# Routing of the second expert layer placed inside the full attention's units and beside the first slot tiles

## The diff under test

A `Late` object holds the buffers of the attention's output, of the routing and of the scattered rows, and lives from the attention's preparation to the end. The second layer has no `route` any more. Its steps are methods that act on one chunk or one group. Chunks 0 to 5 (batches 0 to 2) are projected in units 9, 11, 17, 19, 25 and 26, and their later steps follow in the next four units; groups 0 and 1 are chosen in units 15 and 30 and placed in units 16 and 31; group 0's tiles are scattered in units 17 to 24, one tile for each unit. Chunks 6 and 7, group 2's choice and the scatters of tiles 8 to 31 run beside the slot tiles. Transposes, logits, ranks and projection share one PSUM bank, and the second layer's slot tiles have one bank for transposes and one for results where they had two of each. The addition of the LayerNorm's offset to X moves to GpSimd in the attention's preparation. The normalising of the layer's input moves from VectorE to ScalarE.

```diff
+LAST_CHUNKS = (NCH - 2, NCH - 1)
+LAST_AT = {NCH - 2: 0, NCH - 1: 3}
+LAST_GROUPS = (2,)
+LAST_CHOICE, LAST_RANKS, LAST_PLACE = {2: (11, 12, 13)}, {2: 14}, {2: (15, 16, 17)}
+OUT_AT = {0: 9, 1: 11, 2: 17, 3: 19, 4: 25, 5: 26}
+CHOOSE_AT = {0: 15, 1: 30}
+PLACE_AT = {0: 16, 1: 31}
+SCATTER_AT = {17 + t: (t,) for t in range(8)}
+LAST_SCATTER = tuple(range(8, 32))
+RSTD_BEFORE = {NCH - 2: 9, NCH - 1: 15}
+SCALES_BEFORE = {NCH - 2: 14, NCH - 1: 18}
+ADD_BEFORE = {NCH - 2: 17, NCH - 1: 21}
...
 def full_prepare(...):            # gpsimd
+                pool.wait_ge(b2_set, 2)
+                for c in range(NCH):
+                    tiles = slice(TPC * c, TPC * (c + 1))
+                    pool.wait_ge(added, c + 1)
+                    nc.gpsimd.tensor_tensor(X[:, tiles, :], X[:, tiles, :], b2[:, None, :].broadcast_to([P, TPC, D]),
+                                            ALU.add).then_inc(x_shifted, 1)
...
 def full_heads(...):              # tensor, unit(u), t = 4 to 7
-                        if phase == 0:
-                            output(c, t - 4)
+                        for c in chunks(u, 0):
+                            late.output(nc, pe, bank, c, t - 4)
+                        if t == 4:
+                            for c in chunks(u, 3):
+                                late.turn(nc, pe, bank, c)
+                        if t == 6:
+                            for g in groups(PLACE_AT, u):
+                                late.ranks(nc, pe, bank, g)
+                        if t == 7:
+                            for c in chunks(u, 4):
+                                late.logits(nc, pe, bank, c)
...
-                for c in range(CPB * (B - 1), CPB * B):
-                    for j in range(TPC):
-                        output(c, j)
...
                                   # scalar, unit(u)
+                    for g in groups(PLACE_AT, u):
+                        late.first_exp(nc, act, g)
+                        late.second_exp(nc, act, g)
                     exp(u, 4)
+                    for c in chunks(u, 1):
+                        late.normalise(nc, act, c)
                     exp(u, 5)
                     if more:
                         copy_v(n)
+                    for c in chunks(u, 3):
+                        late.turn_out(nc, act, bank, c)
+                    for c in chunks(u, 2):
+                        late.norm_x(nc, act, X, c)
                     exp(u, 6)
+                    for c in chunks(u, 2):
+                        late.high(nc, act, c)
...
                                   # vector, unit(u)
+                    for c in chunks(u, 1):
+                        late.out_shift(nc, dve, c)
+                    for c in chunks(u, 2):
+                        late.shift_x(nc, dve, c)
+                    for c in chunks(u, 3):
+                        late.low(nc, dve, c)
                     if more:
                         row_maxima(n)
...
                     if n + 1 < U:
                         low(n + 1, 0)
+                    for c in chunks(u, 1):
+                        late.out_add(nc, dve, X, c)
+                        late.stats_of(nc, dve, X, c)
+                    for c in chunks(u, 0):
+                        late.out_stats(nc, dve, bank, c)
+                    for g in groups(PLACE_AT, u):
+                        for part in range(3):
+                            late.place(nc, dve, bank, g, part)
+                    for c in chunks(u, 4):
+                        late.take_logits(nc, dve, bank, c)
+                    for g in groups(CHOOSE_AT, u):
+                        for part in range(3):
+                            late.choose(nc, dve, g, part)
...
                                   # gpsimd, unit(u)
+                    for c in chunks(u, 2):
+                        late.scales(nc, pool, c)
                     if not last:
                         add_tile(pool, G, u, 1)
+                    for c in chunks(u, 1):
+                        late.out_rstd(nc, pool, c)
+                    for c in chunks(u, 3):
+                        late.add_normed(nc, pool, X, c)
+                    for t in SCATTER_AT.get(u, ()):
+                        for k in range(2):
+                            late.scatter(nc, pool, t, k)
                     if not last:
-                        for t in range(2, 4):
+                        for t in range(2, KT):
                             add_tile(pool, G, u, t)
...
 def mixture(..., late=None):
+        NB1 = 2 if late is None else 1
+        psX = [ps(f"psX{h}", [P, 2, 2, P], F16) for h in range(NB1)]
+        psY = [ps(f"psY{h}", [P, 2, D]) for h in range(NB1)]
+        bank = None if late is None else ps("bank", [P, CH])
...
                 def weights(m):   # sync
+                    if late is not None and m in GBASE:
+                        sp.wait_ge(late.placed, GBASE.index(m) + 1)
...
+                    for t in LAST_SCATTER:                     # gpsimd
+                        for c in LAST_CHUNKS:
+                            if t == RSTD_BEFORE[c]:
+                                late.out_rstd(nc, pool, c)
+                            if t == SCALES_BEFORE[c]:
+                                late.scales(nc, pool, c)
+                            if t == ADD_BEFORE[c]:
+                                late.add_normed(nc, pool, X, c)
                         for k in range(2):
+                            late.scatter(nc, pool, t, k)
...
+                def side(m):                                   # tensor; the others have their own
+                    for c in LAST_CHUNKS:
+                        at = m - LAST_AT[c]
+                        if at == -1:
+                            for j in range(TPC):
+                                late.output(nc, pe, bank, c, j)
+                        if at == 5:
+                            late.turn(nc, pe, bank, c)
+                        if at == 7:
+                            late.logits(nc, pe, bank, c)
+                    for g in LAST_GROUPS:
+                        if m == LAST_RANKS[g]:
+                            late.ranks(nc, pe, bank, g)
```

More of the change, by code:

```diff
@@ L43, with __init__ @@
 WS = 64.0
[L46 to L50, removed]
+class Plan:
+    def __init__(self, sizes, sets):
+        self.NG = len(sizes)
+        self.GROUPS = tuple((sum(sizes[:g]), n) for g, n in enumerate(sizes))
+        self.GTILES = tuple(n + NE - 1 for n in sizes)
+        self.GBASE = tuple(sum(self.GTILES[:g]) for g in range(self.NG))
+        self.SLOT_TILES = sum(self.GTILES)
+        self.MAXN = max(sizes)
+        self.MAXJ = self.MAXN // 2
+        self.SETS = sets
+PLAN1 = Plan((8, 16, 8), (1, 4, 4))
+PLAN2 = Plan((8, 16, 8), (1, 4, 4))
 CLEAR = 2
 WBLK = 2 * FF + FC
-MAXJ = max(n for _, n in GROUPS) // 2
 class Stage:
@@ L435, in _ @@
                 sp.wait_ge(zeros_set, 1)
-                for g in range(NG):
+                for g in range(len(slot_rows)):
                     rows = slot_rows[g].rearrange("(p n r) c -> p n r c", p=P, r=CLEAR)
-                    sp.dma_start(rows, zeros[:, None].broadcast_to([P, 2 * GTILES[g] // CLEAR, CLEAR, 2 * D])).then_inc(rows_cleared, 16)
-                sp.wait_ge(rows_cleared, 16 * NG)
+                    sp.dma_start(rows, zeros[:, None].broadcast_to([P, slot_rows[g].shape[0] // (P * CLEAR), CLEAR, 2 * D])).then_inc(rows_cleared, 16)
+                sp.wait_ge(rows_cleared, 16 * len(slot_rows))
             @block.gpsimd
@@ L677, in _, with experts @@
                 project(NT - 1)
-def experts(nc, X, io, scr, tag, first, out=None):
+def experts(nc, X, io, scr, tag, plan):
     with Stage(nc, tag) as st:
@@ L684, in experts @@
         XS, identh = sb("XS", [P, NT, 2, D], F16), sb("identh", [P, P], F16)
[L685 to L688, removed]
+        gate, slot, owner = sb("gate", [P, 2, NT]), sb("slot", [P, 2, NT], U32), sb("owner", [1, plan.SLOT_TILES], U32)
+        W = ExpertWeights(st)
+        route(nc, X, W, XS, identh, gate, slot, owner, io, scr, tag + "r", plan)
+        mixture(nc, X, W, XS, identh, gate, slot, owner, io, scr, tag + "m", plan)
 class ExpertWeights:
@@ L819, in store_constants, with route @@
         nc.scalar.activation(self.KBT[:], psK[0:2 * NE, P:2 * P], ACT.Copy).then_inc(self.k_out, 1)
-def route(nc, X, W, XS, identh, gate, slot, owner, io, scr, tag):
+def route(nc, X, W, XS, identh, gate, slot, owner, io, scr, tag, plan):
     with Stage(nc, tag) as st:
@@ L826, in route @@
         PAIR = 2 * TPC
-        first = W is not None
+        NG, GROUPS, GTILES, GBASE, SLOT_TILES, MAXJ = plan.NG, plan.GROUPS, plan.GTILES, plan.GBASE, plan.SLOT_TILES, plan.MAXJ
         beta = sb("beta", [P, 1])
@@ L872, in _ @@
             def _(sp):
[L873 to L891, removed]
@@ L893, in route @@
-            LOADED = (12 if first else 11) * 16
+                consts = [(identh, io["identh"]), (rank, io["rank"]), (tri, io["tri"]), (ones, io["onesh"]),
```

(118 more changed lines are left out.)

474 lines of the change are left out of this document (357 added, 117 removed).

## The program it belongs to

```python
def _L0_attn_b_ref(x, ...):          # x: LayerNorm of the stream, 4 x 1024 x 128; 8 heads of 64
    ...
    attn = jax.nn.softmax(sim, axis=-1)
    o = jnp.einsum('bhij,bjhd->bihd', attn, v)
    y = _layernorm(o @ W_out + b_out, ln_gamma, ln_beta)
    return (y + x) * RSQRT2

def _L0_ffn_ref(x, gamma, beta, Wr, br, W1, b1, W2, b2):   # 8 experts, F = 512, K = 2
    residual = x
    xn = (x - mu) * jax.lax.rsqrt(var + LN_EPS) * gamma + beta
    probs = jax.nn.softmax(xn @ Wr + br, axis=-1)
    scores, idx = jax.lax.top_k(probs, K)
    ...
    output = jnp.sum(scores[..., None] * (sel_full - c_sel + c_total), axis=2)
    return residual + output
x = x + _L0_attn_b_ref(_layernorm(x, axis=-1), ...)
x = x + _L0_ffn_ref(_layernorm(x, axis=-1), ...)
```

## The kernel as it stood

| | |
|---|---|
| median of 3 executions | 1801.78 us (1796.43 to 1804.42) |
| profiled execution | 1796.2 us, span 1794.4 us, granted clock 0.89 |
| TensorE busy | 1369.1 us (76%) |
| VectorE busy | 1319.9 us (74%) |
| ScalarE busy | 979.1 us (55%) |
| GpSimd busy | 1125.7 us (63%) |

### One profiled run, no edit

The page is one execution under the profiler, slowest core; times in us unless marked ns, Lnnn a source line. Parts: engine busy times, 40 slices in busy tenths (PEclk is TensorE's granted clock), DMA queues, the critical chain, the costliest instruction groups (busy, mean ns, idle before and its releaser), DMA issues. The chain is left out here.

```text
span 1794.4 us, 35338 instructions
## 1 busy us (share of the span) xinstructions
PE 1369.1 (76%) x11889; PEld 759.4 (42%) x11889; DVE 1319.9 (74%) x2573; ACT 979.1 (55%) x2212; POOL 1125.7 (63%) x809
## 2 busy tenths in 40 slices
PE   3658888451989615999999999999999971179891
PEld 2347667351989602222232222322222221168891
DVE  6979999673776755777788877887778876556773
ACT  1369999450767513555555555555555532157671
POOL 5577777347761742777777677677766724577256
PEclk9889999755999856999999999999999985589996
DMA  4325000207888510110011111001111100268783
GB/s 143 88 61 191 0 0 0 98 2 226 274 286 252 169 46 21 24 24 20 20 24 24 24 24 24 22 15 24 24 25 24 24 1 4 78 223 285 233 274 84
DMA packets 102394, 152.87 MB, mean 85 GB/s; under 512 B 25208, under 2 KB 70776, under 8 KB 101752
## 3 DMA queue, kind: packets, MB, share of 16 engines
q1 hardware_dynamic: 77944, 117.95, 22.6%
q0 software_dynamic: 8192, 16.79, 2.9%
q10 hardware_dynamic: 16128, 16.46, 2.6%
HBM read 89.25 MB, written 35.55 MB: 70 GB/s over the span
## 5 line engine op out<-in xcount | busy, mean ns | idle before, releaser
L1643 POOL TENSOR_TENSOR bh_Es<-bh_Es,bh_E 128x1024 f32<-128x1024 f32 x186 | 460.2, 2474 | 69.3 <-ACT bh_E L1849 56.6
L1849 ACT ACTIVATE bh_E<-bh_psS 128x512 f32<-128x512 f32 x512 | 277.7, 594 | 233.7 <-PE bh_psS L1718 233.2
L1742 PE MATMUL bh_psO<-bh_E,bh_V 128*64 128x512 f32 x1024 | 276.9, 620 | 0.0
L1932 DVE TENSOR_REDUCE bh_Mx<-bh_psA 128x1 f32<-128x512 f32 x352 | 233.1, 686 | 26.3 <-PE bh_psA L1697 14.5
L1713 PE MATMUL bh_psS<-bh_QH,bh_KH 128*128 128x512 f16 x512 | 193.8, 389 | 3.8
L1718 PE MATMUL bh_psS<-bh_QL,bh_K 128*128 128x512 f16 x512 | 191.9, 385 | 4.4 <-ACT bh_QL L1840 0.3
L1640 POOL TENSOR_TENSOR bh_Es<-bh_E 128x1024 f32<-128x1024 f32 x31 | 73.0, 2356 | 151.6 <-ACT bh_E L1849 151.6
L1248 POOL DMA_INDIRECT scratch_xs<-f_XS,f_slot x128 | 133.7, 1044 | 38.8 <-issue 38.8
L450 POOL TENSOR_TENSOR a_Qx<-band_Q,band_headm 128x1024 f16<-128x1024 f16 x64 | 121.1, 1892 | 58.9 <-PE a_psS L611 58.9
L485 ACT ACTIVATE a_E<-a_psS,a_nb 128x128 f32<-128x128 f32 x512 | 148.6, 401 | 8.3 <-DVE a_nb L524 8.3
L1926 DVE SCALAR_TENSOR_TENSOR bh_QL<-bh_psA,full_bkq,bh_KH 128x512 f16<-128x512 f32 x64 | 47.9, 748 | 122.8 <-ACT bh_KH L1833 117.9
(11 more groups left out here) (399 smaller groups left out, 4114.3 us busy)
## 6 DMA issues: line engine op xcount, KB each, us to landing
f1m_wbuf<-scratch_wblk SPq DMA_DIRECT2D x53, 514.0 KB
f2m_wbuf<-scratch_wblk SPq DMA_DIRECT2D x53, 514.0 KB
bh_QH<-bh_KH SPq DMA_DIRECT2D x64, 128.0 KB
f1m_xs<-scratch_xs SPq DMA_DIRECT2D x53, 128.0 KB, 4.6
scratch_y<-f1m_ysb ACTq DMA_DIRECT2D x53, 128.0 KB
f2m_xs<-scratch_xs SPq DMA_DIRECT2D x53, 128.0 KB, 4.7
scratch_y<-f2m_ysb ACTq DMA_DIRECT2D x53, 128.0 KB
bh_K<-bh_KH SPq DMA_DIRECT2D x32, 128.0 KB
```

The costliest lines, as they stand in the source:

```text
L1643: engine.tensor_tensor(Es[:], Es[:], E[:, t, :], ALU.add).then_inc(summed, 1)
L1742: ins = nc.tensor.matmul(psO[s][DB * a:DB * (a + 1), :], V[:, s, t, :], E[:, t, a * HALF:(a + 1) * HALF], start=(t == 0), stop=(t == KT - 1))
L1849: nc.scalar.activation(E[:, t, a * HALF:(a + 1) * HALF], score_bank(u, t, a)[:], ACT.Exp, scale=SCALE_B).then_inc(exp_done, 1)
L1932: V_.tensor_reduce(Mx[:, i // 2, i % 2:i % 2 + 1], row_bank(u % 2, i), AX_X, ALU.max).then_inc(max_done, 1)
```

## Timing with the edit

Faster: a run takes 0.59% less time than it did.

The changed kernel takes 1786.71 us (median of 6, 1785.03 to 1790.57) against 1799.26 us for the kernel before (median of 6): a ratio of 0.9941, 95% interval 0.9923 to 0.9958. The 45 us of the forecast came to 12.6 us. The profiled execution took 1787.88 us, its span is 1786.1 us.

What follows compares the result with a forecast made beforehand. TensorE was taken to bound the attention (189.9 of 200 us busy), with an unoverlapped stretch behind it. 95 us gained less 50 given back (30 units, 5 preparation, 15 slot tiles) made 45 us: 1757 us, range 1728 to 1788.

Steps and rivals of the forecast that it cites:

- what the units give back: Attention's units: six chunks' transposes and logits on TensorE, small VectorE steps and 16 GpSimd scatters cost 30 us.
- The preparation: Attention's preparation: eight GpSimd additions of 128x512, 11.88 us for eight alike, partly beside VectorE, cost 5 us.
- The start of the slot tiles: Behind the attention: slot tiles begin near 1487 us instead of 1582, after stage change and about 12 us of loads; 95 us gained.
- The removal: Behind the attention: last output chunks (about 20 us), 63 us to the first scatter and 16 scatters (20 us) leave the path.
- The slot tiles: Second layer's slot tiles: two output chunks, turns, ranks and single banks cost 15 us.
- The outcome on the slow side: Units and slot tiles: 18 units held 5 us each, 53 tiles 0.5 us each, 1817 us; slower: chance 0.05.

## Afterwards

### Why the prediction was wrong

**The main cause.** The direction was right and the size was not: 12.6 us were gained of the 45 forecast, which were 95 us for the earlier start of the slot tiles, less 30 for the attention's units, 5 for its preparation and 15 for the slot tiles. About 19 us of the gain were lost to a collision between VectorE and GpSimd inside the attention's units, which no term of the forecast held. Four VectorE instructions that write the low halves of a chunk's normalised rows take 1.14 us by themselves. They were put in front of the row maxima, at the moment when GpSimd adds up exponentials for the denominators; there they took 4.45 to 5.38 us, in four units of six. TensorE waits for the row maxima, stood still for 4.6 to 7.0 us in each of these units, and went on at a granted clock of 0.50. With nothing changed but a wait that keeps GpSimd's sums until the low halves are written, the kernel took 1767.28 us instead of 1786.71; with the low halves moved behind the row maxima and the transposes one unit later, 1765.81 us.

The Trainium skill has the rule, in "SBUF — State Buffer", section "Who interferes with whom": a VectorE instruction with two SBUF inputs and a GpSimd instruction that reads SBUF share a read interface, and the later one blocks until the first has finished. The trace agrees: both inputs of these instructions lie in SBUF, and the longest single one took 2.51 us, as long as one of GpSimd's sums (2.48 us on average), against 0.34 us for the shortest.

The trace of the kernel before held the sign already. There a small VectorE step with both inputs in SBUF stood in front of the row maxima too:

```profile
L1972 DVE SCALAR_TENSOR_TENSOR bh_shift<-bh_mv,bh_rstd x8: 163/1485/1500, 949.8 to 1489.7; 128x4 f32<-128x4 f32 x8
```

It took 1.48 to 1.50 us six times, each time until a sum on GpSimd had ended, and 0.16 us the two times that it ran behind the attention, with no sum beside it.

**The step that failed: what the units give back (forecast 30 us, measured 46.5).** The 30 us named the work that the units take up (transposes and logits, small VectorE steps, scatters) and set it against busy shares: TensorE 95% busy, VectorE 80%, GpSimd 73%; no term stands for two engines that hold each other. Shares say how much room an engine has, not who stands behind a step or which two engines need the same thing at once. With either remedy the units grew by 27.0 us (757.0 us from first to last reciprocal, 730.0 before), close to the 30 forecast; as the 30 were not added up from parts, that is no proof of them. Of these 27, choosing and placing the second group in the last two units cost 7.3 us; the placing, 5.3 us of dependent VectorE steps (17 of them; the comment in the code ahead of the prediction says 18), stood right in front of the last reciprocal.

**The preparation (forecast 5 us, measured 13.5).** The eight additions on GpSimd were priced rightly, at 11.59 us. That they would partly run beside VectorE at little cost was wrong: they began only at 684.6 us, when VectorE had 10.7 us left, and a step of GpSimd that the next stage waits for came behind them. They slowed VectorE as well: its last four normalising steps took 4.95 us beside them, and 2.91 us with the offset put back. And the change let VectorE wait 4.45 us for two constants at the start, for which the forecast had no term. With the offset added by VectorE as before, 10.1 us of the 13.5 went away, and 4.0 us came back in the units. Most of the other 3.4 is TensorE's clock, 0.50 in the attention's first matmuls where it was 1.00 before; why it was lower stays open.

**The start of the slot tiles (forecast 95 us sooner behind the attention, measured 88).** The removal was read rightly: the last output chunks, the router and the first group's scatters all left the path. The start was set too short: the change of stage and the loads of weights and rows were put at about 13 us behind the attention, and from the new stage's first instructions at 1539.1 us to the first transposes at 1556.2 alone it took 17.1, with TensorE standing still for the last 12.1 of them until rows had landed. The miss is no scatter between executions: from the last reciprocal to the first transposes all five profiles with the change show 24.8 to 25.6 us.

**The slot tiles (forecast 15 us longer, measured 15.2).** Right in size; of its two reasons, the work beside the tiles and the single banks, only the first shows. The whole of it lies in the first group's 15 tiles, beside which the moved work runs (62.6 us from first to last result copy, 47.2 before). The 38 tiles behind have single banks too and took 121.7 us, 121.9 before, so the banks cost nothing that shows there. What they cost within the first 15 was not tried.

**The outcome on the slow side.** The prediction also described what would make the kernel slower: VectorE and GpSimd steps that hold each of 18 units by 5 us, and single banks that cost each of 53 slot tiles 0.5 us, 1817 us in all. The first half is near to what happened in four units, which grew by 5.1 to 7.7 us, but none of it was in the sum. The 1817 us hold the units' part only (60 us on top of 1757); with the banks' it is 1828. And by the schedule 23 units are touched, not 18.

**What stays open.** The first 655 us were 4.0 us longer in the changed kernel's profile. The preparation began at 652.1 to 655.1 us in all five profiles with the change and at 651.1 us in the one without; one profile can't say whether that is more than the spread between executions. With the wait and the offset put back together the kernel took 1758.55 us, within 2 us of the 1757 forecast. That does not bear out the forecast, which had neither edit, and part of the agreement is luck: in that run's profile the units cost 32.9 us, the preparation 3.2, the slot tiles 14.0 and the first stretch 3.6, and the earlier start gave 88.3, so that its span is 35.2 us below that of the kernel before, and not 45; the medians differ by 42.2.

### What to carry to other kernels

When work is moved into a full loop, look beyond the busy shares at what stands behind each new step on its engine: here a step in front of something that the limiting engine waits for cost that engine its whole duration, and the same step behind it nearly nothing. Look also at which other engine reads SBUF at that moment: a VectorE instruction with two SBUF inputs beside GpSimd additions can take as long as the addition, up to 2.5 us here, and not its own 0.3 us. Such a step may show in the trace of the kernel before, as one whose duration differs from place to place. A wait on the engine that has slack can then make the kernel faster.

### What the runs showed of the hardware that was not expected

Four short VectorE instructions beside two long sums on GpSimd did not slip in after the first sum: of the 4.45 us, the first took 1.57 us, until the first sum had ended, one passed, the third took 2.4 us beside the second sum, and the four ended 0.4 us after both.

An indirect DMA on GpSimd did not hold up the same VectorE instructions: beside two of them (0.99 and 0.96 us) the four took 1.14 us.

A pause of 4.6 us on TensorE was followed by 5.6 us of work at a granted clock of 0.50, in which the same matmul took 0.63 us instead of 0.38. With the wait on GpSimd the pause at this place was 1.28 us, the clock stayed at 1.00, and the unit took 24.58 us instead of 30.44: 5.9 us less, for 3.3 us less of standing still.
